# Attention and experts on one core: where the biases of queries, keys and router logits are added, and how attention's output product is multiplied

## The chip, the cores and the metric

One Trainium2 chip, one core of it. The time is device microseconds (us) of one launch, the median of three runs.

## What is computed

A transformer layer over 16 sequences of 256 tokens of width 256: causal self-attention, cross-attention to a context of the same size, and a mixture of eight experts (two for each token), each with a residual and a layer norm. All is fp32. Per attention:

```python
Q = (q_in @ wq + bq).reshape(Bq, Sq, H, HD)          # H = 16 heads, HD = 16
Kp = (k_in @ wk + bk).reshape(Bq, Sk, H, HD)
V = (v_in @ wv + bv).reshape(Bq, Sk, H, HD)
scores = jnp.einsum('bqhd,bkhd->bhqk', Q, Kp) / jnp.sqrt(jnp.float32(HD))
a = jax.nn.softmax(scores, axis=-1)
o = jnp.einsum('bhqk,bkhd->bqhd', a, V).reshape(Bq, Sq, Dm)
return o @ wo + bo
...
router_weights = jax.nn.softmax(xf @ rw + rb, axis=-1)
```

## The kernel before, in words

`attention_program` (L83 to L895) runs first, then routing (L966), the experts and the combination (L1471), which the change doesn't touch. Attention works on 32 items: items 0 to 15 are self-attention of the 16 sequences, 16 to 31 cross-attention. It is a pipeline written out by hand. Each engine runs the same loop over cycles c from -5 to 35 (`CYCLES`, L207), and in a cycle over eight slots p = 0 to 7, one for each pair of heads. In cycle c the kernel transposes the input of item c+4 (`turn`), projects queries, keys and values of item c+3 (`proj`), takes the scores and row maxima of item c+1 (`smax`), the weights, their exponentials and the products with the values of item c (`now`), finishes item c-1 (`fin`) and normalizes item c-2 (`norm`). For cross items the router's logits of item c-3 follow. Engines meet only through semaphores; each runs its instructions in the order in which they are written.

A product of two fp32 matrices is made in one of two ways. `split_product` (L647) makes three matmuls for each 128 rows of contraction, from operands kept as a high part (rounded to fp32r) and a low part (the rest, also fp32r): high by high, high by low, low by high. ScalarE writes a high part (Copy), VectorE the low part (value less high). A plain fp32 matmul shows as two records in the trace.

What the change touches, engine by engine:

- **TensorE** (L642 to L895). In every slot it issues `scores` of the pair (L661: waits until VectorE has reduced the pair before, as there is one score bank), then `weights` (L687: waits for ScalarE's exponential of the pair before), then other work. Slot 0: the logits of a cross item (L796 to L802: for each of 2 tiles a fp32 matmul of one row of ones by the bias rb, then two of x2t by the router weights, all 8 columns wide), row maxima transposed, the last values, and the first half of the queries. Slot 1: the second half of the queries and the first half of the keys. Slot 2: the transposes of heads (`head_rows`), the second half of the keys. `project` (L752) begins each of these four halves with a matmul that has 2 rows of contraction, bias (high and low part) by a row of ones (L758), and goes on with `split_product`. Slot 3: waits for the low part of the queries (L836, because the values go to the same bank), projects the values, multiplies the first weights by values, transposes the heads. Slot 4: values' second half, row maxima. Slot 5: transposes the input of `turn` (L861, into the bank from which ScalarE copies `ot`), then the output product o @ wo: 4 plain fp32 matmuls (L871, 8 records). Slots 6 and 7: values, transposes.
- **ScalarE** (L417 to L523). In each slot first the exponential of the pair. Then in slot 0 the negated maxima and the copy of the logits (L487), in slot 2 the high part of the queries (`high_part`, L459, one Copy of 128x512), in slot 3 that of the keys, in slot 4 the copy `ot` of the transposed heads (L499), in slot 5 values, in slot 6 the high part of the input.
- **VectorE** (L525 to L640). In each slot first the maximum over the pair's scores (L549, L553). Then in slot 0 `divide`, in slot 1 the statistics of the norm, in slot 2 the low part of the queries (`low_part`, L577) and the second `divide`, in slot 3 the low part of the keys, in slot 6 `y` (L631, output product and residual) and the low part of the input.
- **SyncE's queue** (L215) issues the loads at the start in the order of L261 to L281, among them the biases (L266), then the copies of the bias parts into rows (L276); it writes queries and keys to a scratch in DRAM (`write_bounce`, L245) and reads them back in the layout of the heads (`read_stack`, L252).
- Weights are split at the start (`halve` L421, `split` L529), two ahead of the loop and four in cycles -3, -1, 2 and 3. The weights of the output product are not split.

Of the kernel before, what the change touches and what calls it, by code (L numbers as in the profile page):

```python
# [12 lines left out]
P = 128  # L13
# [69 lines left out]
def attention_program(nc, x, ctxt, sa, ca, ln1, ln2, router, tables, out):  # L83
# [3 lines left out]
    with stack:  # L87
# [16 lines left out]
        names = ["sq", "sk", "sv", "cq", "ck", "cv"]  # L104
        biased = ["sq", "sk", "cq", "ck"]
        w_hi = {n: sb(f"w_{n}_hi", [P, DC, D], F32R) for n in names}
        w_lo = {n: sb(f"w_{n}_lo", [P, DC, D], F32R) for n in names}
        w_o = {n: sb(f"w_{n}", [P, DC, D]) for n in ("so", "co")}
        bias_in = sb("bias_in", [len(biased), D])
        bias_high = sb("bias_high", [len(biased), D], F32R)  # L110
        bias_low = sb("bias_low", [len(biased), D], F32R)

        bias_rows = sb("bias_rows", [P, D], F32R)
        one_rows = sb("one_rows", [P, S], F32R)
# [4 lines left out]
        rb_sb = sb("rb_sb", [1, E])  # L119
# [11 lines left out]
        staged = [x_in[5], x_in[6], c_in[0], c_in[1], c_in[0], c_in[1]]  # L131
        staging = [0, 1, 2, 3, 2, 3]
        landing = [1, 1, 1, 1, 2, 2]
# [19 lines left out]
        ot = sb("ot", [P, DC, S])  # L153
# [20 lines left out]
        ld_w, w_split, w_halved = [sem(f"ld_w{k}") for k in range(4)], sem("w_split"), sem("w_halved")  # L174
        ld_bias, ld_rows, ld_wo, const_made = sem("ld_bias"), sem("ld_rows"), sem("ld_wo"), sem("const_made")
        ones_made, ones_placed, const_copied = sem("ones_made"), sem("ones_placed"), sem("const_copied")
        one_rows_made, bias_halved, bias_split, bias_placed = (sem(n) for n in ("one_rows_made", "bias_halved", "bias_split", "bias_placed"))
# [16 lines left out]
        dve_tr, dve_y = sem("dve_tr"), sem("dve_y")  # L194
        dve_stats, dve_mean = sem("dve_stats"), sem("dve_mean")
        pool_res, pool_eps, pool_rstd, pool_z = sem("pool_res"), sem("pool_eps"), sem("pool_rstd"), sem("pool_z")
        pe_x2t, pe_lg, act_x2t, act_lg = sem("pe_x2t"), sem("pe_lg"), sem("act_x2t"), sem("act_lg")
# [18 lines left out]
        def _(eng):  # L216
            def load_weight(k):
                eng.dma_start(staged[k][:, :, :], w_dram[names[k]].rearrange("(a p) n -> p a n", p=P)).then_inc(ld_w[staging[k]], 16)

            def load_x(it):  # L220
# [3 lines left out]
                if it in (5, 6):  # L224
                    eng.wait_ge(w_split, it - 4)
                if is_cross(it):
# [37 lines left out]
            for k, n in enumerate(biased):  # L264
                for i in range(DC):
                    eng.dma_start(bias_in[k:k + 1, i * P:(i + 1) * P].rearrange("o (g d) -> o g d", d=HD),  # L266
                                  b_dram[n].rearrange("(o g c d) -> c o g d", o=1, c=DC, d=HD)[i]).then_inc(ld_bias, 16)
            load_weight(3)
# [13 lines left out]
            for c in CYCLES:  # L282
# [17 lines left out]
                if c == 0:  # L300
                    for k in (4, 5):
                        eng.wait_ge(w_split, k - 1)
                        load_weight(k)
# [1361 lines left out]
```

## Time and profile before

| | us |
|---|---|
| median of three runs (lowest, highest) | 1428.33 (1426.49, 1432.58) |
| the profiled execution's own time | 1442.61 |
| its span, first to last instruction | 1440.8 |
| TensorE, VectorE, ScalarE busy in the span | 1293.4, 912.9, 861.6 |
| mean granted TensorE clock | 0.922 of full speed |

Attention takes about the first 844 us, routing some 50, the experts about 490, the combination the last 50. The profile's timeline lists single instructions with their start, their duration, the engine, the source line, output and inputs, and in brackets how long the engine had been idle and what released it. A matmul's end is modelled, so what a matmul costs the engine is read from start to start. The granted clock is 1.00 at 2.4 GHz and 0.50 at 1.2 GHz.

### The profile page before, as it was taken

The page shows a single profiled execution, that of the slowest core. Times are in us where ns is not written, and L with a number is a line of the kernel's source. Part 1 is how long each engine was busy: PE and PEld are TensorE (multiplying, and loading weights), DVE is VectorE, ACT ScalarE, POOL GpSimd, SP SyncE. Part 2 cuts the span into 40 slices and gives each one's busy share as a digit, 9 for nine tenths or more (in the row PEclk, how much of TensorE's full clock was granted, in tenths as well). Part 3 has the DMA queues.
Part 4 walks back from the last instruction along what each step waited for, and adds up shares of the span by engine and source line. Part 5 has one row for each costly group of instructions (what it writes and reads, how often), then busy time and mean ns, then how long its engine had stood idle before and what let it go on. Part 6 is the DMA issues. An engine that isn't in the chain of part 4 may idle for free. (4 is left out here: it accounts for less than half of the span.)

```text
span 1440.8 us, 33134 instructions
## 1 busy us (share of the span) xinstructions
PE 1293.4 (90%) x11719; PEld 1073.6 (75%) x11719; DVE 912.9 (63%) x1585; ACT 861.6 (60%) x1674; POOL 573.7 (40%) x802
## 2 busy tenths in 40 slices
PE   5689999999999999999999822999999999999955
PEld 4567777777776677777775522999999999999933
DVE  1245655556567655664666247788888888788635
ACT  1134444444545644554555402899999999899835
POOL 3003334243243324232242416255555555455348
PEclk9569999999999987997997855899999999999988
DMA  3776767768778665675753004876777777677355
GB/s 105 155 158 133 140 144 147 139 141 157 157 166 156 154 126 116 144 134 131 140 118 54 24 18 136 285 238 233 235 234 234 234 236 229 224 235 230 108 182 183
DMA packets 169528, 234.55 MB, mean 163 GB/s; under 512 B 19794, under 2 KB 129874, under 8 KB 169426
## 3 DMA queue, kind: packets, MB, share of 16 engines
q1 hardware_dynamic: 159378, 204.30, 56.5%
q0 software_dynamic: 10048, 28.85, 6.6%
q8 instruction: 69, 1.13, 0.4%
q14 instruction: 33, 0.27, 0.1%
HBM read 175.97 MB, written 56.39 MB: 161 GB/s over the span
## 5 line engine op out<-in xcount | busy, mean ns | idle before, releaser
L442 ACT ACTIVATE probs<-t_bank 128x768 f32<-128x768 f32 (+1 forms) x256 | 235.1, 918 | 348.7 <-PE t_bank L710 195.0
L549 DVE TENSOR_REDUCE maxima<-s_bank 128x4 f32<-128x1024 f32 x128 | 156.5, 1223 | 134.5 <-PE s_bank L673 134.5
L1409 DVE TENSOR_TENSOR wl<-w_raw,wh 128x512 fp32r<-128x512 f32 x312 | 215.3, 692 | 23.6 <-ACT wh L1375 2.9
L553 DVE TENSOR_REDUCE maxima<-s_bank 128x6 f32<-128x768 f32 x128 | 122.5, 957 | 143.5 <-PE s_bank L683 143.5
L1375 ACT ACTIVATE wh<-w_raw 128x512 fp32r<-128x512 f32 x312 | 198.6, 638 | 6.6 <-PEq L970 6.6
L1451 PE MATMUL h_bank<-xh,wh 128*128 128x256 f32 x624 | 180.6, 289 | 1.5 <-DVE xl L1413 1.5
L1451 PE MATMUL h_bank<-xl,wh 128*128 128x256 f32 x624 | 177.3, 284 | 0.0
L1451 PE MATMUL h_bank<-xh,wl 128*128 128x256 f32 x624 | 176.8, 283 | 0.0
L1433 PE MATMUL y_bank<-wh,hl 128*128 128x256 f32 x624 | 176.2, 282 | 0.0
L1433 PE MATMUL y_bank<-wh,hh 128*128 128x256 f32 x624 | 175.9, 282 | 0.2 <-DVE hl L1403 0.2
L1433 PE MATMUL y_bank<-wl,hh 128*128 128x256 f32 x624 | 175.6, 281 | 0.0
L1403 DVE TENSOR_TENSOR hl<-h,hh 128x256 fp32r<-128x256 f32 x312 | 132.9, 426 | 60.9 <-ACT h L1365 55.8
L1365 ACT ACTIVATE hh<-h_bank,b_sb 128x256 fp32r<-128x256 f32 x312 | 149.6, 479 | 34.5 <-PE h_bank L1451 25.7
L1365 ACT ACTIVATE h<-h_bank,b_sb 128x256 f32<-128x256 f32 x312 | 148.6, 476 | 0.0
L393 POOL TENSOR_TENSOR var_eps<-mean_var,eps 128x2 f32<-128x2 f32 x32 | 6.2, 195 | 350.2 <-DVE mean_var L615 350.2
L726 PE MATMUL av_bank<-probs,v_aug 128*32 128x256 f32 (+1 forms) x2048 | 129.5, 372 | 0.0
L1451 PEld LDWEIGHTS h_bank<-xh,wh 128*128 128x128 f32 x624 | 120.5, 193 | 1.9 <-issue 1.9
L1451 PEld LDWEIGHTS h_bank<-xl,wh 128*128 128x128 f32 x624 | 120.6, 193 | 0.0
L1433 PEld LDWEIGHTS y_bank<-wh,hh 128*128 128x128 f32 x624 | 120.0, 192 | 0.6 <-DVE hl L1403 0.6
L1451 PEld LDWEIGHTS h_bank<-xh,wl 128*128 128x128 f32 x624 | 120.5, 193 | 0.0
L1433 PEld LDWEIGHTS y_bank<-wl,hh 128*128 128x128 f32 x624 | 117.4, 188 | 0.0
L1433 PEld LDWEIGHTS y_bank<-wh,hl 128*128 128x128 f32 x624 | 117.4, 188 | 0.0
(263 smaller groups left out, 2991.9 us busy)
## 6 DMA issues: line engine op xcount, KB each, us to landing
w_raw<-in_L_xattn_e_w_dram SPq DMA_DIRECT2D x78, 1024.0 KB, 5.5
q_stack<-qk_bounce SPq DMA_DIRECT2D x64, 256.0 KB, 4.4
k_stack<-qk_bounce SPq DMA_DIRECT2D x64, 256.0 KB, 7.1
qk_bounce<-q_hi SPq DMA_DIRECT2D x32, 256.0 KB
qk_bounce<-q_lo SPq DMA_DIRECT2D x32, 256.0 KB
qk_bounce<-k_hi SPq DMA_DIRECT2D x32, 256.0 KB
qk_bounce<-k_lo SPq DMA_DIRECT2D x32, 256.0 KB
q_stack<-qk_bounce SPq DMA_DIRECT2D x64, 128.0 KB, 4.8
```

The lines of the kernel that those rows point to most:

```text
L393: g.tensor_tensor(var_eps[:, :], mean_var[j][:, :, 1], eps[:, :], ALU.add).then_inc(pool_eps, 1)
L442: a.activation(probs[g % 2][:, 2 * (p % 2):2 * (p % 2) + 2].rearrange("p h a s -> p h (a s)")[:, :, 0:cols], t_bank[:, :].rearrange("p (h ...
L549: v.tensor_reduce(maxima[s][:, :, half, :, i].rearrange("p q c -> p c q"), s_bank[:, :].rearrange("p (c q k) -> p c q k", c=2, q=ST), axis ...
L553: v.tensor_reduce(maxima3[s][:, :, half, :, i].rearrange("p q c -> p c q"), s_bank[:, :].rearrange("p (c n) -> p c n", c=2)[:, :, 0:3 * P] ...
L726: last = pe.matmul(av_bank[VW * hh:VW * hh + VW, S * (g % 2) + q0:S * (g % 2) + S], v_aug[k][:, t, GH * g + hh, :], pr, start=(t == 0), st ...
L1365: last = a.activation(to[j % HS][:, :], h_bank[j % HB][:, 0:BLK], ACT.Gelu, bias=b1_sb[j2][:, j:j + 1])
L1375: a.activation(piece(wh[near.parity], j), piece(w_raw[near.parity], j), ACT.Copy).then_inc(act_w, 1)
L1403: v.tensor_tensor(hl[j % HS][:, :], h[j % HS][:, :], hh[j % HS][:, :].bitcast(F32), ALU.subtract).then_inc(dve_hl, 1)
L1409: v.tensor_tensor(piece(wl[near.parity], j), piece(w_raw[near.parity], j), piece(wh[near.parity], j).bitcast(F32), ALU.subtract).then_inc( ...
L1433: last = pe.matmul(y_bank[b.parity][t // 2][:, t % 2 * D:(t % 2 + 1) * D], l[m % HS][:, ts], r, start=(m == 0 and n == 0 and t % 2 == 0), ...
L1451: last = pe.matmul(h_bank[j % HB][:, 0:BLK], l[p][:, cols], r[p][:, a, :], start=(n == 0), stop=(n == 3 * DC - 1))
```

## The change

The biases of queries and keys leave TensorE. They are loaded as columns (one value for each partition) and added twice: by ScalarE where it writes the high part (now two Identity activations of 128x256 with a bias column in place of one Copy of 128x512), and by VectorE where it writes the low part (now two instructions of 128x256: value plus bias column, less high part). The logits' bias is added by VectorE as it moves them out of PSUM, in slot 1; ScalarE's copy and TensorE's two matmuls with the row of ones go. The output product becomes a `split_product`: wo is split like the other weights (two more splits, in cycles -2 and -1, and the later ones move to cycles 2, 3 and 6), ScalarE's copy gives `ot_hi`, and VectorE writes `ot_lo` in slot 4. TensorE waits for `ot_lo` ahead of the transposes of slot 5 and of the product. At the start 8 loads of bias rows and 8 copies of their parts go, and 8 loads of bias columns come.

```diff
+            def load_bias(n):
+                for i in range(DC):
+                    eng.dma_start(qk_bias[n][:, i:i + 1], b_dram[n].rearrange("(g c d) -> c g d", c=DC, d=HD)[i],
+                                  allow_slow_non_contiguous=True).then_inc(ld_bias, 16)
...
+                if it == 4:
+                    eng.wait_ge(w_split, 5)
+                    eng.wait_ge(pe_bv, 1)
...
-            for k, n in enumerate(biased):
-                for i in range(DC):
-                    eng.dma_start(bias_in[k:k + 1, i * P:(i + 1) * P].rearrange("o (g d) -> o g d", d=HD),
-                                  b_dram[n].rearrange("(o g c d) -> c o g d", o=1, c=DC, d=HD)[i]).then_inc(ld_bias, 16)
-            load_weight(3)
+            for n in ("sq", "sk"):
+                load_bias(n)
+            for k in (3, 4):
+                load_weight(k)
...
-            eng.wait_ge(bias_split, 1)
-            for k in range(len(biased)):
-                for part, t in enumerate((bias_high, bias_low)):
-                    eng.dma_start(bias_rows[32 * k + part:32 * k + part + 1, :].bitcast(F32),
-                                  t[k:k + 1, :].bitcast(F32)).then_inc(bias_placed, 16)
+            for n in ("cq", "ck"):
+                load_bias(n)
...
...
+                if it == 0:
+                    eng.wait_ge(ld_bias, 16 * DC * len(qk_bias))
...
-                a.activation(proj_hi[q][:, :, :].rearrange("p c t -> p (c t)"), misc[bk][:, :], ACT.Copy).then_inc(high, 1)
+                bias = qk_bias[("c" if is_cross(it) else "s") + q]
+                for i in range(DC):
+                    last = a.activation(proj_hi[q][:, i, :], misc[bk][:, i * S:(i + 1) * S], ACT.Identity, bias=bias[:, i:i + 1])
+                last.then_inc(high, 1)
...
-                        if there(norm - 1) and is_cross(norm - 1):
-                            it = norm - 1 - B
-                            eng.wait_ge(pe_lg, it + 1)
-                            a.activation(tables.lg[:, it * ST:(it + 1) * ST, :],
-                                         misc[0][:, S:S + ST * E].rearrange("p (t e) -> p t e", e=E), ACT.Copy).then_inc(act_lg, 1)
...
-                            a.activation(ot[:, :, :].rearrange("p c t -> p (c t)"), misc[0][:, :], ACT.Copy).then_inc(act_ot, 1)
+                            a.activation(ot_hi[:, :, :].rearrange("p c t -> p (c t)"), misc[0][:, :], ACT.Copy).then_inc(act_ot, 1)
...
-                v.tensor_tensor(proj_lo[q][:, :, :].rearrange("p c t -> p (c t)"), misc[bk][:, :],
-                                proj_hi[q][:, :, :].rearrange("p c t -> p (c t)").bitcast(F32), ALU.subtract).then_inc(ready, 1)
+                bias = qk_bias[("c" if is_cross(it) else "s") + q]
+                for i in range(DC):
+                    last = v.scalar_tensor_tensor(
+                        out=proj_lo[q][:, i, :], in0=misc[bk][:, i * S:(i + 1) * S], scalar=bias[:, i:i + 1],
+                        in1=proj_hi[q][:, i, :].bitcast(F32), op0=ALU.add, op1=ALU.subtract)
+                last.then_inc(ready, 1)
...
+                    if p == 1 and there(norm - 1) and is_cross(norm - 1):
+                        it = norm - 1 - B
+                        eng.wait_ge(pe_lg, it + 1)
+
+                        wait(eng, act_m, 2 * done(now))
+                        v.tensor_tensor(tables.lg[:, it * ST:(it + 1) * ST, :],
+                                        misc[0][:, S:S + ST * E].rearrange("p (t e) -> p t e", e=E),
+                                        rb_row[:, :].unsqueeze(1).to_broadcast([P, ST, E]), ALU.add).then_inc(dve_lg, 1)
...
+                    if p == 4 and there(fin):
+                        eng.wait_ge(act_ot, done(fin))
+                        v.tensor_tensor(ot_lo[:, :, :].rearrange("p c t -> p (c t)"), misc[0][:, :],
+                                        ot_hi[:, :, :].rearrange("p c t -> p (c t)").bitcast(F32), ALU.subtract).then_inc(dve_ot, 1)
...
-                at = 32 * biased.index(w + q)
-                pe.matmul(dst, bias_rows[at:at + 2, i * P:(i + 1) * P], one_rows[at:at + 2, :], start=True, stop=False)
...
-                                pe.matmul(dst, ones_row[0:1, 0:P], rb_sb[:, :], start=True, stop=False)
                                 for i in range(DC):
-                                    last = pe.matmul(dst, x2t[:, i, t * P:(t + 1) * P], rw_sb[:, i, :], start=False, stop=(i == DC - 1))
+                                    last = pe.matmul(dst, x2t[:, i, t * P:(t + 1) * P], rw_sb[:, i, :],
+                                                     start=(i == 0), stop=(i == DC - 1))
...
-                            wait(eng, act_ot, done(fin))
+                            wait(eng, dve_ot, done(fin))
...
-                            wo = w_o["co" if is_cross(fin) else "so"]
+                            if fin == 0:
+                                eng.wait_ge(w_split, 5)
+                            eng.wait_ge(dve_ot, done(fin))
+                            n = "co" if is_cross(fin) else "so"
                             for t in range(ST):
-                                for i in range(DC):
-                                    last = pe.matmul(misc[2][:, t * D:(t + 1) * D], ot[:, i, t * P:(t + 1) * P], wo[:, i, :],
-                                                     start=(i == 0), stop=(i == DC - 1))
+                                last = split_product(
+                                    misc[2][:, t * D:(t + 1) * D],
+                                    lambda a: ot_hi[:, a, t * P:(t + 1) * P], lambda a: ot_lo[:, a, t * P:(t + 1) * P],
+                                    lambda a: w_hi[n][:, a, :], lambda a: w_lo[n][:, a, :])
```

## Rows read from the trace of the kernel before

**Rows 1.** Table by windows, 200 to 300 us: busy us and instructions of each engine, clock, DMA.

```profile
200.00:300.00 100.00, 96.44 (x1171) 74.22 (x1172) 57.03 (x97) 47.34 (x78) 39.11 (x52) 1.00 0.72 144
```

**Rows 2.** Timeline of VectorE: the `y` of consecutive items, two self, three cross.

```profile
256.19 0.68 DVE L631 TENSOR_TENSOR y<-misc,x_in 128x512 f32<-128x512 f32 x1
...
278.49 0.68 DVE L631 TENSOR_TENSOR y<-misc,x_in 128x512 f32<-128x512 f32 x1
...
631.99 0.68 DVE L631 TENSOR_TENSOR y<-misc,x_in 128x512 f32<-128x512 f32 x1
...
655.77 0.68 DVE L631 TENSOR_TENSOR y<-misc,x_in 128x512 f32<-128x512 f32 x1
...
686.83 0.68 DVE L631 TENSOR_TENSOR y<-misc,x_in 128x512 f32<-128x512 f32 x1
```

**Rows 3.** Table by windows, within the last of these cycles: same columns as rows 1.

```profile
660.00:670.00 10.00, 10.00 (x50) 6.92 (x51) 3.21 (x8) 2.35 (x5) 1.04 (x3) 0.52 0.78 134
```

**Rows 4.** Timeline of TensorE, a self cycle, slot 2: the keys' second half.

```profile
266.69 0.38 PE L758 MATMUL misc<-one_rows,bias_rows 2*128 2x256 f32 x1
...
267.00 0.38 PE L651 MATMUL misc<-xt_hi,w_sk_hi 128*128 128x256 f32 x1
...
267.22 0.28 PE L651 MATMUL misc<-xt_lo,w_sk_hi 128*128 128x256 f32 x1
267.34 0.28 PE L651 MATMUL misc<-xt_hi,w_sk_lo 128*128 128x256 f32 x1
```

**Rows 5.** Timeline of the same cycle: the queries' parts and the values' first matmul.

```profile
266.98 0.59 ACT L464 ACTIVATE q_hi<-misc 128x512 fp32r<-128x512 f32 x1
...
267.60 0.69 DVE L582 TENSOR_TENSOR q_lo<-misc,q_hi 128x512 fp32r<-128x512 f32 x1 [0.79 <-ACT q_hi L464]
...
268.77 0.39 PE L651 MATMUL misc<-w_sv_hi,xt_hi 128*128 128x256 f32 x1
```

**Rows 6.** Timeline of a cross cycle: the same three instructions.

```profile
620.64 0.59 ACT L464 ACTIVATE q_hi<-misc 128x512 fp32r<-128x512 f32 x1
...
621.27 0.69 DVE L582 TENSOR_TENSOR q_lo<-misc,q_hi 128x512 fp32r<-128x512 f32 x1 [0.62 <-ACT q_hi L464]
...
622.03 0.38 PE L651 MATMUL misc<-w_cv_hi,ct_hi 128*128 128x256 f32 x1
```

**Rows 7.** Timeline among the experts, two activations with a bias column, back to back.

```profile
1049.76 0.48 ACT L1365 ACTIVATE hh<-h_bank,b_sb 128x256 fp32r<-128x256 f32 x1
...
1050.13 0.47 ACT L1365 ACTIVATE h<-h_bank,b_sb 128x256 f32<-128x256 f32 x1
```

**Rows 8.** Groups of VectorE: busy us, mean ns of one, idle before.

```profile
L1606 DVE SCALAR_TENSOR_TENSOR y_last<-got,weight,y 128x256 f32<-128x256 f32 x16 | 7.6, 476 | 19.4 <-PE y L1594 19.4
...
L610 DVE BATCH_NORM_STATS2 stats<-y 128x6 f32<-128x256 f32 x64 | 23.8, 414 | 0.0
```

**Rows 9.** Timeline, slots 4 and 5: a self item's product; a cross item's `ot` and after.

```profile
275.18 1.89 PE L871 MATMUL misc<-w_so,ot 128*128 128x256 f32 x8
...
602.50 0.59 ACT L499 ACTIVATE ot<-misc 128x512 f32<-128x512 f32 x1
...
604.08 1.23 DVE L549 TENSOR_REDUCE maxima<-s_bank 128x4 f32<-128x1024 f32 x1 [1.56 <-PE s_bank L673]
...
604.20 0.66 PE L658 MATMUL misc<-ident,x_in 128*128 128x128 f32 x4
```

**Rows 10.** Timeline of TensorE, a cross cycle: first logit bias, maxima after the logits.

```profile
611.61 0.38 PE L799 MATMUL misc<-rb_sb,ones_row 1*128 1x8 f32 x2
...
613.25 0.38 PE L739 MATMUL misc<-ident,maxima 128*8 128x128 f32 x2
```

**Rows 11.** Timeline of the start: SyncE's queue twice, TensorE's first scores.

```profile
10.82 0.60 SPq L276 DMA_DIRECT2D bias_rows<-bias_high  x1
...
31.67 0.61 SPq L249 DMA_DIRECT2D qk_bounce<-q_hi  x1
...
52.38 0.58 PE L677 MATMUL s_bank<-k_stack,q_stack 48*128 48x256 f32 x2 [6.88 <-DMA k_stack<-qk_bounce]
```

## What the change does to the time, predicted before it was run

> **What bounds the kernel now.** I read first the table by windows, for how busy each engine is in a stage: in self-attention TensorE is busy 96.4 us of 100, VectorE 57, ScalarE 47, the DMA engines 0.72 of the time, at full clock [rows 1]. So attention runs at TensorE's pace, unless it waits in places that the modelled matmul ends hide. Second, the timeline at one instruction that comes once a cycle, `y`: a self cycle lasts 278.49 - 256.19 = 22.30 us, a cross cycle with logits 655.77 - 631.99 = 23.78, and one of them 686.83 - 655.77 = 31.06 [rows 2]. Within the last the granted clock is 0.52, half speed, with TensorE busy throughout [rows 3]. Ten cycles carry logits and projections together; three of them in this execution are long, by 7.3 us (31.06 - 23.78), so the clock is a second cost that TensorE's own work doesn't explain. Third, the timeline inside the slots that the change touches, from start to start of matmuls, and what ScalarE and VectorE do meanwhile. The experts, routing and combination are not touched and stand at zero.
>
> **The bias matmuls, off TensorE.** One takes 267.00 - 266.69 = 0.31 us to the next start, although a plain matmul of the same width takes 267.34 - 267.22 = 0.12; the first after it takes 0.22 [rows 4]. I take the 0.22 as staying, because a matmul of full height follows one of 49 or 64 rows there too, and 0.31 as going. Four a cycle: one in slot 0, two in slot 1, one in slot 2. The first three stand ahead of nothing but more TensorE work: 0.93 us a cycle. If a matmul that is removed leaves its switch behind, 0.12 goes for each; that is the lower end, and the third rival.
>
> **The queries' parts, and what becomes of the fourth.** In slot 2 ScalarE writes `q_hi` in 0.59 us, VectorE `q_lo` in 0.69, and in slot 3 TensorE waits for that before the values. In the self cycle `q_lo` ends at 268.29 and the values start at 268.77, 0.48 us of slack [rows 5]; in the cross cycle it ends at 621.96 and they start at 622.03, so 0.07 us is all the reaction and there is no slack [rows 6]. Now ScalarE has two activations with a bias column. The pair among the experts has just this form: starts 0.37 apart, the last 0.47 long, together 0.84, so 0.25 more [rows 7]. VectorE has two instructions with a scalar column: 0.476 us alone; back to back such instructions save about 0.04 each (23.8 / 64 = 0.37 against 0.414), so some 0.86 and 0.17 more [rows 8]. The chain grows by 0.42. Its ends: 0.05, were ScalarE's pair as fast as one Copy and VectorE's halves as short as the 0.37; and 0.63, with no overlap (0.96 - 0.59 and 0.95 - 0.69). I take 0.42, because its rows have the form. The chain hangs on the exponential of slot 2, hence on slot 2's weights, which the fourth bias matmul comes behind. So the values start, against slot 2's weights, 0.42 - 0.48 + 0.07 = 0.01 later in a self cycle and 0.42 later in a cross cycle. The fourth 0.31 is lost, and TensorE stands for 0.3 us (self) and 0.7 us (cross) ahead of the values. By the Trainium skill (ScalarE: Activation LUTs, "What ACT_TABLE_LOAD costs") an activation with a bias column takes 280 ns and 0.833 ns an element, with 93 ns of overlap between two, which speaks against splitting one Copy in two. That is an estimate of 0.89 us for the pair and would put the time 1.4 us up; the rows' 0.84 is a measured duration and decides. The keys' parts grow alike, but TensorE asks for them a slot later, behind values; that cover is over 1 us. What is queued behind the longer pairs: on ScalarE the next exponential, on VectorE the second division and slot 3's maximum, which allows slot 4's scores. Slot 4 starts later itself by the wait, so I cost them at nothing; without that cover it would be 0.2 us a cycle.
>
> **The output product.** Before: eight records, 1.89 us with the last 0.38 long, a step of 0.216 [rows 9], 1.72 in all. After: twelve steps of 0.12 [rows 4] or a little less (0.116), 1.39 to 1.44. 0.33 goes. The bounds are nothing and 0.43 (1.72 less eleven steps). TensorE now waits for `ot_lo` instead of `ot`: ScalarE ends `ot` at 603.09, VectorE would write `ot_lo` in 0.69 to 603.8, while it sits idle 1.56 us before 604.08, and TensorE reaches the transposes at 604.20 [rows 9]. Hidden, with 0.4 us to spare. If that cover goes, it costs the 0.33 again; the maximum queued behind it on VectorE would then be late too.
>
> **The logits.** From the first bias record to the maxima behind the logits is 613.25 - 611.61 = 1.64 us [rows 10]. Twelve records become eight, all of full height: 0.22 and seven steps of 0.12 are 1.06, so 0.6 goes (ends: 0.55, a third by count, and 0.68, eight plain steps). VectorE's addition in slot 1 goes beside its 43% of idle time; TensorE asks for it in slot 2, behind scores that need slot 1's maximum anyway. Behind it are queued the statistics of the norm, for GpSimd, which has 60% idle [rows 1].
>
> **The start.** SyncE's queue issues without a gap from 10.82, where 8 copies of bias parts begin, to 31.67, where the first queries are written out; the first scores wait for that data until 52.38 [rows 11]. The 8 copies leave at 0.60 and a gap of 0.03 each: 5.1 us. The 8 loads of rows become 8 of columns, whose price no row shows: I take them as equal; between nothing gained and all 5.1 lost again. The two further splits fall into cycles -2 and -1, where ScalarE and VectorE mostly wait for DMA; SyncE's load of item 4 now waits for one of them, done ten us earlier by the order of the loop: nothing.
>
> **The sum.** 14 self cycles x (0.93 + 0.33 - 0.01) = 17.5; 4 cycles of cross work without logits x (0.93 + 0.33 - 0.42) = 3.4; 10 with logits x 1.44 = 14.4; two filling cycles at half clock, twice 0.93 each, 3.7; six emptying cycles, 6 x 0.6 of logits and 4 x 0.33 of product less twice 0.69 for an uncovered `ot_lo`, 3.5; start 5.1; in the three long cycles TensorE's part counts double over the half-clock stretch, about 1 each, 3. Together 50.6: the profiled execution's own 1442.6 becomes 1392. The median of the runs, 1428.3, lies 14.3 below that execution, as two long cycles fewer would make it (14.6), so two of the last term don't apply: 1428.3 - 48.6 = 1379.7. **I forecast 1380 us.**
>
> **Rivals.**
> - The clock falls more often. Nothing in the change is aimed at it. The falls come only where TensorE passes from transposes through the logits, and that stretch gets shorter, for fewer of them; but every cycle changes its length, so that the luck of ten cycles is drawn anew. Each costs 7.3. Two to six more: 1395 to 1424. Seven or more turn the sign, since 48.6 / 7.3 = 6.7; all ten, where the median run seems to have one, 1380 + 66 = 1446, **slower than before**. Against: seven of ten stayed at full clock [rows 2], and the self cycles, whose work is nearest to the shorter stretch, all did.
> - The chain of the queries is short after all (0.05): TensorE keeps the fourth 0.31 in 14 cycles and loses 0.05 instead of 0.42 in the other 14: 9.7 less, 1370. Against: rows 7 and 8.
> - The switch between heights stays when the bias matmul goes, and moves to its neighbour: each of three saves 0.12, 0.19 x 3 x 28 = 16 less gained, 1396. For it: 0.31 is far above 0.12 and only a switch explains it. Against: two switches became one, and the 0.22 of the first full matmul is already in the count. The Trainium skill (TensorEngine Tiling, "Key Properties") says that a change of tiling mode drains TensorE; the 0.31 agrees.
> - `ot_lo` is late: the 0.33 are eaten and some 0.3 more in 28 cycles, 1398. This is also the way in which the change wouldn't do what it says.
> - VectorE's maximum over the single score bank sets the pace, and attention hardly moves: start and emptying only, about 1416. For it: slots 6 to 0 do wait on it. Against: TensorE at 96% [rows 1].
>
> **How the numbers follow.** Forecast 0.48; short chain 0.13; switch stays 0.12; two to six more falls 0.12, seven or more 0.05; late `ot_lo` 0.05; VectorE's pace 0.05. The range takes in the chain's short end with a fall fewer (1364) and three falls more, or switch and start together, at 1405; outside are VectorE's pace, the many falls and half of the few, 0.16. A measurement of this kernel tells about 0.5% from no change, 7.1 us. Slower by more than that needs eight falls: 0.04. Within it are six or seven falls and the worst of VectorE's pace: 0.04. Faster: 0.92.
>
> **What would show it.** `y` every 21.05 us in self cycles and 22.35 in cross cycles with logits; the values' first matmul 0.07 us behind `q_lo` in both kinds, and named as waiting for it; twelve matmuls in 1.4 us and no wait on `ot_lo`; the first scores near 47 us; long cycles counted by their clock. I am wrong if self cycles shorten by less than 0.9 or more than 1.6, if TensorE waits elsewhere than ahead of the values, or if half-clock stretches outnumber three.

## The result, and the profile after

| us | before | after |
|---|---|---|
| median (lowest, highest) of 4 runs each | 1430.45 (1426.49, 1448.84) | 1363.60 (1362.58, 1369.08) |
| the profiled execution's own time | 1442.61 | 1363.81 |
| its span | 1440.8 | 1361.6 |
| mean granted TensorE clock | 0.922 | 0.944 |

The ratio is 0.9549, with a 95% interval of 0.9509 to 0.9590. In a later set of runs the changed kernel had 1366.30 us beside 1441.98 for the one before (ratio 0.9477, 0.9401 to 0.9552). So the change takes 4.5% to 5.2%, some 67 to 76 us. I had forecast 1380 us, 48.6 less than the 1428.3 on record then.

**Windows, as [rows 1] and [rows 3].** The first row is the same stretch of self-attention. The second lies in the cross stage, where the kernel before had 0.52 in the clock column.

```profile
200.00:300.00 100.00, 94.25 (x1250) 75.78 (x1251) 65.72 (x123) 52.81 (x93) 41.30 (x55) 1.00 0.76 152
...
660.00:670.00 10.00, 9.67 (x103) 7.17 (x102) 7.28 (x9) 7.36 (x12) 1.64 (x3) 1.00 0.65 175
```

TensorE fell from 96.4 to 94.3 us busy of 100: it now waits a little more. The clock is 1.00 in both.

One wait of TensorE is as it was: slot 0's scores stand for VectorE's maximum of the pair before, in a self cycle 0.89 us before and after (the first row is the kernel before), in a cross cycle 0.34 and 0.33.

```profile
258.77 0.38 PE L677 MATMUL s_bank<-k_stack,q_stack 48*128 48x256 f32 x2 [0.89 <-DVE maxima L553]
...
239.35 0.39 PE L684 MATMUL s_bank<-k_stack,q_stack 48*128 48x256 f32 x2 [0.89 <-DVE maxima L548]
```

**`y`, as [rows 2]**, on VectorE's timeline: two consecutive items of self-attention, three of cross-attention.

```profile
299.53 0.68 DVE L638 TENSOR_TENSOR y<-misc,x_in 128x512 f32<-128x512 f32 x1
...
320.43 0.68 DVE L638 TENSOR_TENSOR y<-misc,x_in 128x512 f32<-128x512 f32 x1
...
643.33 0.68 DVE L638 TENSOR_TENSOR y<-misc,x_in 128x512 f32<-128x512 f32 x1
...
665.39 0.68 DVE L638 TENSOR_TENSOR y<-misc,x_in 128x512 f32<-128x512 f32 x1
...
687.07 0.68 DVE L638 TENSOR_TENSOR y<-misc,x_in 128x512 f32<-128x512 f32 x1
```

A self cycle is now 20.90 us (22.30 before), a cross cycle with logits 22.06 and the last 21.68 (23.78 and 23.39 before). None between items 17 and 27 is longer than 22.28; the kernel before had 29.55, 31.06 and 31.06 there.

**Where in the cycle it went.** I took the first scores of each slot from TensorE's timeline, in one self and one cross cycle of each kernel, and worked out the lengths by subtraction (slots 1 and 2 below are, for the self cycle after, 244.73 - 242.23 and 246.89 - 244.73):

| slot, us | self before | self after | cross before | cross after |
|---|---|---|---|---|
| 0 (logits in the cross cycle; first half of the queries) | 3.17 | 2.88 | 4.89 | 3.88 |
| 1 (second half of the queries, first of the keys) | 3.29 | 2.50 | 3.10 | 2.30 |
| 2 (transposes, second half of the keys) | 2.67 | 2.16 | 2.49 | 1.97 |
| 3 (the values wait for the low part of the queries) | 3.14 | 3.66 | 3.16 | 4.07 |
| 5 (output product) | 3.19 | 2.87 | 2.99 | 2.68 |

Slots 4, 6 and 7 are the same within 0.02. The columns add up to 1.39 us less in a self cycle and 1.73 in a cross cycle with logits; from `y` to `y` it is 1.39 (22.31 to 20.92, the mean of the 13 cycles) and 1.72 (23.78 to 22.06).

**TensorE in slots 1 and 2 after**, as [rows 4]: the queries' last matmul, the keys' first two, the next slot's scores, and in slot 2 the transposes with the first two matmuls behind them.

```profile
243.80 0.28 PE L658 MATMUL misc<-xt_hi,w_sq_lo 128*128 128x256 f32 x1
243.92 0.28 PE L658 MATMUL misc<-xt_hi,w_sk_hi 128*128 128x256 f32 x1
244.03 0.29 PE L658 MATMUL misc<-xt_lo,w_sk_hi 128*128 128x256 f32 x1
...
244.73 0.39 PE L684 MATMUL s_bank<-k_stack,q_stack 48*128 48x256 f32 x2
...
245.59 0.66 PE L755 MATMUL misc<-ident,heads_t 128*128 128x128 f32 x4
246.01 0.36 PE L658 MATMUL misc<-xt_hi,w_sk_hi 128*128 128x256 f32 x1
246.21 0.28 PE L658 MATMUL misc<-xt_lo,w_sk_hi 128*128 128x256 f32 x1
...
246.89 0.39 PE L684 MATMUL s_bank<-k_stack,q_stack 48*128 48x256 f32 x2
```

And the same place in slot 1 before, with the bias matmul between queries and keys:

```profile
263.81 0.28 PE L651 MATMUL misc<-xt_hi,w_sq_lo 128*128 128x256 f32 x1
264.02 0.38 PE L758 MATMUL misc<-one_rows,bias_rows 2*128 2x256 f32 x1
264.33 0.38 PE L651 MATMUL misc<-xt_hi,w_sk_hi 128*128 128x256 f32 x1
264.56 0.28 PE L651 MATMUL misc<-xt_lo,w_sk_hi 128*128 128x256 f32 x1
```

From the queries' last matmul to the keys' second it was 264.56 - 263.81 = 0.75 us and is 244.03 - 243.80 = 0.23. Of the 0.52, only 0.31 is the bias matmul's own step; the rest is the step into it, 0.21 where the plain one is 0.12, and the one behind it, 0.23 in place of 0.11. In slot 2, likewise, the transposes need 0.42 to the next start (246.01 - 245.59); before it was 0.59, to the bias matmul at 266.69 of [rows 4].

**The queries' chain after**, as [rows 5] for the self cycle and [rows 6] for the cross cycle.

```profile
246.47 0.83 ACT L469 ACTIVATE q_hi<-misc,b_sq 128x256 fp32r<-128x256 f32 x2
...
247.34 0.88 DVE L579 SCALAR_TENSOR_TENSOR q_lo<-misc,b_sq,q_hi 128x256 fp32r<-128x256 f32 x2 [1.03 <-ACT q_hi L469]
...
248.27 0.38 PE L658 MATMUL misc<-w_sv_hi,xt_hi 128*128 128x256 f32 x1 [0.45 <-DVE q_lo L579]
...
587.75 0.83 ACT L469 ACTIVATE q_hi<-misc,b_cq 128x256 fp32r<-128x256 f32 x2
...
588.62 0.88 DVE L579 SCALAR_TENSOR_TENSOR q_lo<-misc,b_cq,q_hi 128x256 fp32r<-128x256 f32 x2 [0.85 <-ACT q_hi L469]
...
589.55 0.38 PE L658 MATMUL misc<-w_cv_hi,ct_hi 128*128 128x256 f32 x1 [0.85 <-DVE q_lo L579]
```

The values' first matmul stands 0.05 us behind the end of `q_lo` in both (247.34 + 0.88, 588.62 + 0.88) and is named as waiting for it, 0.45 and 0.85 us. ScalarE's pair takes 0.83, VectorE's 0.88.

**The logits after**, on TensorE's timeline, as [rows 10]: the first of them and the maxima behind them.

```profile
580.55 1.06 PE L807 MATMUL misc<-rw_sb,x2t 128*128 128x8 f32 x8
581.47 0.38 PE L746 MATMUL misc<-ident,maxima 128*8 128x128 f32 x2
```

The logits take 0.92 us (1.64 before).

**The output product after**, as [rows 9], on the timeline of a self cycle: the two parts, the transposes ahead of it, its first two matmuls, and the next scores.

```profile
252.29 0.59 ACT L494 ACTIVATE ot_hi<-misc 128x512 fp32r<-128x512 f32 x1
...
252.92 0.69 DVE L629 TENSOR_TENSOR ot_lo<-misc,ot_hi 128x512 fp32r<-128x512 f32 x1 [0.79 <-ACT ot_hi L494]
...
254.21 0.66 PE L665 MATMUL misc<-ident,x_in 128*128 128x128 f32 x4
254.62 0.36 PE L658 MATMUL misc<-w_so_hi,ot_hi 128*128 128x256 f32 x1
254.82 0.28 PE L658 MATMUL misc<-w_so_lo,ot_hi 128*128 128x256 f32 x1
...
256.21 0.39 PE L684 MATMUL s_bank<-k_stack,q_stack 48*128 48x256 f32 x2
```

`ot_lo` is done at 253.61, 0.6 us ahead of the transposes at 254.21, which wait for nothing; in the cross cycle it is 0.4 us. From the product's start to the next scores it is 1.59.

**The start**, as [rows 11]: the queries are written out 5.48 us earlier, the first scores come 4.91 earlier.

```profile
26.19 0.61 SPq L252 DMA_DIRECT2D qk_bounce<-q_hi  x1
...
47.47 0.58 PE L684 MATMUL s_bank<-k_stack,q_stack 48*128 48x256 f32 x2 [6.92 <-DMA k_stack<-qk_bounce]
```

**The books.** Of the 79.2 us by which the profiled spans differ, 11.1 went up to the first `y` (122.33 to 111.22; the start and the filling of the pipeline), 18.0 over the 13 self cycles behind it (1.39 each), 4.3 over the four cycles to item 17, 37.3 over the ten to item 27 (10 x 1.72 and 20.1 of clock), 7.9 over the last four (the emptying), 0.6 behind them.

### The profile page after: what moved, and what is told of

Same layout as the page of the kernel before. It is cut to its first block and busy times, and to the rows that moved or that the text cites. A ratio compares the mean times of both kernels' runs of the same rounds, so it can differ in the third digit from the quotient of the medians.

```text
span 1361.6 us, 33183 instructions
## 1 busy us (share of the span) xinstructions
PE 1185.2 (87%) x11655; PEld 1013.0 (74%) x11655; DVE 941.7 (69%) x1700; ACT 875.4 (64%) x1724; POOL 571.6 (42%) x801
## 5 line engine op out<-in xcount | busy, mean ns | idle before, releaser
L733 PE MATMUL av_bank<-probs,v_aug 128*32 128x256 f32 (+1 forms) x2048 | 124.3, 360 | 0.0
```

Of the source, the lines that this page charges most:

```text
L733: last = pe.matmul(av_bank[VW * hh:VW * hh + VW, S * (g % 2) + q0:S * (g % 2) + S], v_aug[k][:, t, GH * g + hh, :], pr, start=(t == 0), st ...
```

## Experiments

Each kernel differs from the one before or the changed one by the edit whose main lines are shown; "..." stands for lines left out. Times are medians of 4 runs. They come from several sets, and the changed kernel itself had 1363.60 us in one and 1366.30 in another, so 3 us between sets say nothing; cycles and slots are read from one profiled execution of each kernel. A fall is a stretch at half the clock, counted between items 17 and 27 by the cycles that are longer than their neighbours.

**1. Biases of queries and keys alone** (the kernel before, with this part of the change)

```diff
-                pe.matmul(dst, bias_rows[at:at + 2, i * P:(i + 1) * P], one_rows[at:at + 2, :], start=True, stop=False)
...
+                    last = a.activation(proj_hi[q][:, i, :], misc[bk][:, i * S:(i + 1) * S], ACT.Identity, bias=bias[:, i:i + 1])
...
+                    last = v.scalar_tensor_tensor(
+                        out=proj_lo[q][:, i, :], in0=misc[bk][:, i * S:(i + 1) * S], scalar=bias[:, i:i + 1],
+                        in1=proj_hi[q][:, i, :].bitcast(F32), op0=ALU.add, op1=ALU.subtract)
...
```

> The kernel before with only the biases of queries and keys moved (columns, ScalarE pair, VectorE pair, no bias matmuls, no copies at the start). My theory: the step of a bias matmul is 0.42 us where it stood between two products of full height (slot 1, q to k) and 0.31 elsewhere, the fourth (slot 2) is lost to the chain of the queries' parts, so a self cycle falls from 22.30 to about 21.25 us and y of item 0 comes about 10 us earlier than the 122.33 of before; in all 42 to 45 us under the kernel before. Rival, the terms as predicted: 21.38 per self cycle, y of item 0 earlier by 8, in all 35 to 38 us. Rival, that the end of the half-clock stretches is owed to this part: the trace shows none of the three long cross cycles (29.8, 31.0, 29.8 us), and the whole is 50 us or more under.

1402.93 us, before 1436.05 in the same set, ratio 0.9747 (0.9683 to 0.9810). Self cycles take 21.24, 1.07 less, as expected; a cross cycle with logits 23.10, 0.68 less. The first `y` came at 115.19, 7.1 earlier and not 10; what the changed kernel has beyond that may come with its new order of loads, or with the clock, which is at half for much of the filling. Six cycles carry a fall: this part didn't end them. The whole is 33 us below the kernel before, not 42. How far the falls account for the 9 that are missing can't be told from medians: in the profiled executions, 37.2 us apart, they cost some 15 us here and 20 before, and 3 us of what is missing there are the first `y`.

**2. The logits' bias alone**

```diff
-                                pe.matmul(dst, ones_row[0:1, 0:P], rb_sb[:, :], start=True, stop=False)
...
+                        v.tensor_tensor(tables.lg[:, it * ST:(it + 1) * ST, :],
+                                        misc[0][:, S:S + ST * E].rearrange("p (t e) -> p t e", e=E),
+                                        rb_row[:, :].unsqueeze(1).to_broadcast([P, ST, E]), ALU.add).then_inc(dve_lg, 1)
...
```

> The kernel before with only the logits' bias moved from TensorE to VectorE. As predicted 0.6 us for each of 10 cross cycles, 6 us in all (1430 to 1424); after a second look 0.72 each, 7 us, and the cross cycles with logits at 23.0 to 23.1 us instead of 23.78. If the half-clock stretches of the cross stage belong to the logits' two 1-row matmuls (the rival on the clock), no cycle above 25 us is left and the trace loses a further 20 us.

1406.49 us, ratio 0.9773 (0.9711 to 0.9834): 30 us for two tiny matmuls a cycle. Cycles with logits take 23.05, 0.73 less; that explains 7 us. The rival on the clock holds: between items 17 and 27 no fall is left, which is 20 us in the profiled execution.

**3. The output product in one part again** (the changed kernel)

```diff
-                                last = split_product(
-                                    misc[2][:, t * D:(t + 1) * D],
-                                    lambda a: ot_hi[:, a, t * P:(t + 1) * P], lambda a: ot_lo[:, a, t * P:(t + 1) * P],
-                                    lambda a: w_hi[n][:, a, :], lambda a: w_lo[n][:, a, :])
+                                for i in range(DC):
+                                    last = pe.matmul(misc[2][:, t * D:(t + 1) * D], ot[:, i, t * P:(t + 1) * P], w_o[n][:, i, :],
+                                                     start=(i == 0), stop=(i == DC - 1))
...
```

> The changed kernel with the output product in one part again (4 plain float32 matmuls of 128x512, one copy of the attended heads, no low part). Theory: the product costs 0.25 to 0.33 us more in each of 32 cycles (1.72 to 1.83 us from its start to the next scores, where the changed kernel has 1.60), and nothing else moves: 8 to 11 us slower than the changed kernel, about 1373. Rival, ot_lo's subtraction is what delays the products in the changed kernel: then this one is no slower, 1364.

1373.28 us, 9.7 above the changed kernel's 1363.60. Self cycles take 21.24, cross cycles 22.37, each 0.31 more, and all of it is in slot 5 (3.18 where the changed kernel has 2.87). `ot_lo` delays nothing.

**4. Is it the matmul or its height, the rows of contraction?** (the kernel before; the biases of queries and keys are left out, one product is counted twice)

```diff
-                pe.matmul(dst, bias_rows[at:at + 2, i * P:(i + 1) * P], one_rows[at:at + 2, :], start=True, stop=False)
+                pe.matmul(dst, w_hi[w + q][:, 0, i * P:(i + 1) * P], hi[:, 0, :], start=True, stop=False)
```

> The kernel before with each bias matmul of 2 rows replaced by one of 128 rows (the high weight times the high activations once more; the biases of queries and keys are left out and a product is doubled). Theory: the 0.31 us step is a switch between heights of the tile and not the matmul, so the step falls to 0.12 us where the neighbour is of full height, and the 0.39 us first matmul that follows loses its extra: per self cycle 3 x 0.31 + 0.42 becomes 4 x 0.12 to 0.22, 0.5 to 0.8 us less, and the kernel is 14 to 24 us faster than before at unchanged order. Rival, any extra matmul costs what this one did: no difference from before (within 0.3%).

1409.11 us, ratio 0.9804 (0.9743 to 0.9865). The same place in slot 1, on this kernel's timeline; the second row is the matmul that stands where the bias was:

```profile
252.44 0.28 PE L651 MATMUL misc<-xt_hi,w_sq_lo 128*128 128x256 f32 x1
252.56 0.28 PE L757 MATMUL misc<-xt_hi,w_sk_hi 128*128 128x256 f32 x1
252.68 0.28 PE L651 MATMUL misc<-xt_hi,w_sk_hi 128*128 128x256 f32 x1
```

As many matmuls as before, and a self cycle of 21.17 instead of 22.31: 1.14 less, more than the 0.5 to 0.8 that I had expected. Each costs its plain 0.12. In slots 0 to 2 this kernel has 3.00 + 2.72 + 2.28 = 8.00 us, the one before 9.13, the changed one 7.54. So of the 1.59 us that leave these slots with the bias matmuls, 0.46 is the four matmuls and 1.13 the change of height: with the same number of matmuls it goes.

**5 and 6. What makes the clock fall: two matmuls more among the logits**, of one row and of full height (the changed kernel; the results are overwritten, so these matmuls only take time)

```diff
                                 dst = misc[0][:, S + t * E:S + (t + 1) * E]
+                                pe.matmul(dst, ones_row[0:1, 0:P], rb_row[0:1, :], start=True, stop=True)
```

> The changed kernel with a 1-row float32 matmul (128x8, the row of ones by the logits' bias) put back ahead of each of the two groups of the logits; its result is overwritten, so it only takes TensorE's time. Theory: it is these matmuls that bring the half-clock stretches of the cross stage. Then cross cycles with logits take 22.8 us at the full clock (22.06 + 0.73) and the granted clock falls at least twice between items 17 and 27, each fall costing 1.5 to 7.3 us: 7 us and 4 to 20 more, about 1378. Rival: the falls came from the kernel's whole pace or from the 2-row matmuls; then no fall, and 1371.

1399.68 us. Cycles at full clock take 22.78, 0.72 more; six of ten carry a fall, four of 1.5 us and two of 3.0. The whole is 36 us above 1363.60, far more than I had expected; in the profiled executions 30.6 more: 19.2 in these ten cycles, 6.9 in the emptying.

```diff
                                 dst = misc[0][:, S + t * E:S + (t + 1) * E]
+                                pe.matmul(dst, x2t[:, 0, t * P:(t + 1) * P], rw_sb[:, 0, :], start=True, stop=True)
```

> The same with a full-height float32 matmul (the first of the group once more, overwritten) in place of the 1-row one. If the height is what costs, each of the two costs one more step of the logits' matmuls, 0.05 to 0.1 us, 1 to 2 us in all, no fall of the clock, 1365. If any further matmul in that place costs the same, 7 us as before and the falls as in the run with one row.

1387.88 us, 24.3 above the changed kernel. Of what I expected, "no fall" failed, and so did "the same cost". The one cycle at full clock takes 22.71 where the changed kernel has 22.28 (one cycle of its ten is longer by 0.21), so each matmul costs 0.22, against 0.36 for one of one row; and nine of ten cycles carry a fall, the most of all kernels. On this kernel's timeline it is 1.36 us from the first of the logits to the maxima behind them:

```profile
588.05 0.39 PE L806 MATMUL misc<-rw_sb,x2t 128*128 128x8 f32 x2
...
589.41 0.38 PE L746 MATMUL misc<-ident,maxima 128*8 128x128 f32 x2
```

And the table by windows of the same stretch (columns as in [rows 1]; the clock is the last but two):

```profile
587.00:589.50 2.50, 2.19 (x21) 2.01 (x22) 2.12 (x4) 2.02 (x4) 0.00 (x0) 1.00 1.07 188
589.50:591.00 1.50, 1.50 (x19) 0.51 (x16) 0.44 (x2) 0.37 (x1) 0.00 (x0) 0.68 1.18 183
591.00:592.50 1.50, 1.50 (x9) 1.17 (x6) 0.00 (x0) 0.60 (x1) 0.00 (x0) 0.50 1.16 110
592.50:594.00 1.50, 1.50 (x12) 1.14 (x11) 0.31 (x1) 0.07 (x1) 0.00 (x0) 0.69 1.15 145
594.00:596.00 2.00, 2.00 (x20) 1.83 (x19) 1.92 (x7) 0.95 (x1) 0.00 (x0) 1.00 1.16 153
```

The clock falls right behind the logits and is back at full by 594. TensorE is counted as busy all through the logits and the fall; the 0.31 us that it is idle in the first row lie ahead of the scores at 587.31, a wait that the kernels before and after have there too (0.34 and 0.33). So it isn't the height.

In the kernel before the same place looks like this, in the cycle that runs to 686.83: the last logits, the maxima behind them, and the windows.

```profile
660.34 1.02 PE L801 MATMUL misc<-rw_sb,x2t 128*128 128x8 f32 x4
661.22 0.59 PE L739 MATMUL misc<-ident,maxima 128*8 128x128 f32 x2
...
660.00:665.00 5.00, 5.00 (x30) 3.04 (x31) 1.07 (x3) 1.33 (x4) 0.00 (x0) 0.54 1.15 155
665.00:670.00 5.00, 5.00 (x22) 3.88 (x22) 2.13 (x5) 1.02 (x1) 1.04 (x3) 0.50 0.42 113
670.00:675.00 5.00, 5.00 (x25) 4.00 (x23) 2.32 (x4) 1.51 (x2) 4.84 (x6) 0.50 0.00 0
```

0.54 over the first five us means half clock from about 660.4 on, among the last logits; it lasts to 677.4. The fall of run 6 lasts from 590.0 to 593.4 and costs 1.5 us, this one 17 us and costs 7.3. All 31 falls between items 17 and 27, in all profiles, begin 1.0 to 3.3 us after the first logits' matmul of their cycle, nine of them before the last one.

**7. The chain without its growth** (the changed kernel, parts of queries and keys by one instruction of 128x512 each; leaves the biases of queries and keys out)

```diff
-                for i in range(DC):
-                    last = a.activation(proj_hi[q][:, i, :], misc[bk][:, i * S:(i + 1) * S], ACT.Identity, bias=bias[:, i:i + 1])
-                last.then_inc(high, 1)
+                a.activation(proj_hi[q][:, :, :].rearrange("p c t -> p (c t)"), misc[bk][:, :], ACT.Copy).then_inc(high, 1)
...
```

> The changed kernel with the high and low parts of queries and keys each written by one instruction of 128x512 instead of two of 128x256; leaves the biases of queries and keys out. Theory: the chain of the queries' parts sets the values' start, so the 0.45 us (self) and 0.85 us (cross) wait ahead of the values shrinks by the pair's excess (0.24 on ScalarE, 0.18 on VectorE, 0.42 together) and most of it reaches the cycle: 0.35 to 0.42 us a cycle over 31 cycles, 11 to 13 us faster than the changed kernel, 1351. Rival: the keys' parts or the maxima hold the next slot anyway, so that less than half of it arrives: 1358 or more.

1352.35 us, 11.3 less than the changed kernel. Self cycles take 20.50, cross cycles 21.63, 0.42 and 0.43 less, and all of it is in slot 3 (3.24 and 3.65). The growth of the chain costs just that, in both kinds of cycle.

**8. The high part of the queries ahead of slot 2's exponential**

```diff
-                    if p == 2 and there(proj):
+                    if p == 1 and there(proj):
                         high_part(proj, "q", 1, pe_q, act_q)
```

> The changed kernel with ScalarE's high part of the queries moved ahead of slot 2's exponential (from behind it). TensorE's projection of the queries is done at 243.9 + 0.28 us in the cycle looked at, ScalarE is idle from 244.02 to 245.76, so the pair is hidden there, and VectorE's low part starts right behind the maximum of slot 2 (246.3 instead of 247.34). Theory: the wait ahead of the values vanishes in both stages: 0.45 x 13 + 0.5 x 4 + 0.85 x 10 us, 16 us faster than the changed kernel, 1348. Rival: the next maximum on VectorE or the exponential becomes what TensorE waits for in slot 3 or 4, and less than half arrives: 1356 or more.

1344.92 us, ratio to the kernel before 0.9357 (0.9284 to 0.9430): 18.7 below the changed kernel, and the fastest of all. Only the order on ScalarE differs. On this kernel's timeline:

```profile
240.47 0.84 ACT L469 ACTIVATE q_hi<-misc,b_sq 128x256 fp32r<-128x256 f32 x2
...
242.57 0.87 DVE L579 SCALAR_TENSOR_TENSOR q_lo<-misc,b_sq,q_hi 128x256 fp32r<-128x256 f32 x2
...
244.12 0.39 PE L658 MATMUL misc<-w_sv_hi,xt_hi 128*128 128x256 f32 x1
```

The high part is made in slot 1 and `q_lo` ends at 243.44, 0.7 us before the values; they wait for nothing. Slot 3 is back at 3.15 and 3.17, the lengths of the kernel before. Self cycles take 20.42, cross cycles 21.14.

**9. The same two matmuls elsewhere in the cycle** (as run 6, but in slot 1)

```diff
                     if p == 1 and there(proj):
+                        if there(norm - 1) and is_cross(norm - 1):
+                            for t in range(ST):
+                                pe.matmul(misc[1][:, S:S + E], x2t[:, 0, t * P:(t + 1) * P], rw_sb[:, 0, :], start=True, stop=True)
                         project(proj, "q", 1, 1, pe_q)
```

> The changed kernel with the same two extra full-height float32 matmuls (128x8) per cross cycle with logits as in the run with full rows, but in slot 1, ahead of the second half of the queries' projection, instead of among the logits; overwritten results. If a fall of the clock is owed to the length of the run of small products in one place (after the transposes of slot 7, the logits), it does not come here: cycles of 22.7 us, no half-clock stretch between items 17 and 27, 6 to 7 us slower than the changed kernel. If it is the amount of small products in a cycle, wherever they stand, the falls come as before: cycles of about 24.0 us, 20 us slower or more.

1372.01 us, 5.7 above the changed kernel of this set. The cycle is 22.51, 0.44 more just as in run 6, but no cycle between items 17 and 27 carries a fall. What decides there is where the matmuls stand. The first cycle of the emptying does carry one (21.29 us at a clock of 0.76, 17.67 in the changed kernel); in the emptying falls come in nearly every profile, with two more matmuls or without.

**10. The changed kernel again**, unaltered

> The changed kernel once more, unaltered, on the chip of this set, so that the others have it beside them: 1363 to 1366 us, self cycles of 20.93 and cross cycles of 22.06 us with no half-clock stretch between items 1 and 27.

1366.30 us. Cycles as expected, but for one: 23.80 where its first profile has 22.28, a fall of 1.52. So the expectation of no fall failed, and the changed kernel isn't quite free of them.

**11. The low part early as well** (run 8, with VectorE's low part ahead of slot 2's maximum)

```diff
                 for p in range(SLOTS):
+                    if p == 2 and there(proj):
+                        low_part(proj, "q", 1, act_q, dve_q)
                     if there(smax):
                         reduce_pair(smax, p)
...
```

> As the run with the queries early (high part ahead of slot 2's exponential), with VectorE's low part ahead of slot 2's maximum as well. TensorE no longer waited ahead of the values there, so an earlier low part can give nothing, and it puts slot 2's maximum 0.3 to 0.9 us later, for which the scores of slot 3 wait if they have less to spare than that (slot 2's maximum ended 242.66 and the scores of slot 3 began about 243.3). Expected: equal to the run with the high part alone (1345) or up to 0.3 us a cycle slower (1355). Rival: the keys' low part and the maxima behind it come earlier and shorten the cycle further, 1340 or less.

1352.35 us, 7.4 more than run 8 (measured in another set). Self cycles are the same 20.42. A cross cycle is 21.61, 0.47 more where I had allowed 0.3, all in slot 2, which ends in a wait of the next scores:

```profile
579.77 0.50 PE L679 MATMUL s_bank<-k_stack,q_stack 48*128 48x256 f32 x4 [0.40 <-DVE maxima L544]
```

VectorE's maximum of slot 2 is now queued behind the low part, and TensorE can't write the next scores until it is done.

## Why the prediction was right, and where it was off

The sign, the costs on the engines and the place of the new wait came out, the clock did not; the time is 16 us below the forecast, at the low edge of the range. That edge, 1364, stood for a short chain with one fall fewer. The chain wasn't short, so that the time lies just there is luck: other things that the sum had too small or left out came to as much. By its steps:

- **The queries' chain.** Right. The prediction had the values 0.01 later against slot 2's weights in a self cycle and 0.42 in a cross cycle. Slots 2 and 3 together went from 5.81 to 5.82 and from 5.65 to 6.04: 0.01 and 0.39. The growth of 0.42 is what run 7 takes back. So slot 2's bias matmul brought nothing, as said. The estimate of 0.89 for the pair from the figures of the Trainium skill (ScalarE: Activation LUTs, "What ACT_TABLE_LOAD costs") is a little high; the trace has 0.83.
- **The other three bias matmuls.** The term was 3 x 0.31 = 0.93; slots 0 and 1 lost 1.08. I had counted the 0.22 of the first full matmul as staying everywhere. That is true where matmuls of another shape stand ahead of it, the products with the values (128*32) in slot 0 and the scores (48 to 64 rows) in slot 1: it still takes 0.23 and 0.22 there. It is not true between queries and keys, where 0.21 + 0.31 + 0.23 became 0.12 + 0.11. It was to be read in the timeline before; I had looked at slot 2 alone. The rival that the switch stays is refuted by run 4: 1.13 of 1.59 was the switch, and it went. The Trainium skill (TensorEngine Tiling (Array Packing), "Key Properties") says that changing the tiling mode drains TensorE. The steps of 0.21, 0.31 and 0.23 around the 2-row matmul fit that, if a change of height is such a change; no run here shows a drain by itself.
- **The output product.** Predicted 0.33, measured 0.31 (run 3); `ot_lo` has the 0.4 us to spare that I saw in a cross cycle, and 0.6 in a self cycle.
- **The logits.** Predicted 0.6 a cycle, measured 0.73 (run 2): the eight records that stay take 0.92, not 1.06.
- **Start, filling, emptying.** The start's 5.1 is 4.9 in the trace; column loads cost what rows did (1.24 us a pair against 1.28). With the filling I had 8.8 and the trace has 11.1; the emptying gave 7.9 for 3.5. Both run largely at half the clock, and its stretches there differ from run to run: the first `y` of the unaltered changed kernel came at 111.22 in one profile and at 114.09 in another, only 1.1 ahead of run 1's 115.19. How much of the excess belongs to the change stays open.
- **The clock: the step that failed.** The sum kept the three falls, expecting that the ten cycles would draw their luck anew; chances stood only for more of them, and one fewer only widened the range. In its place: a part of the change ends them between items 17 and 27, the logits' bias, whose own price there is 7 us. Over the profiles of all kernels with two extra matmuls among the logits (the one before, runs 1, 4, 5, 6) 30 of 50 cycles carry a fall, over those without (after, runs 2, 3, 7 to 11) one of 80; each count is of one execution. The three long cycles of the kernel before were also not alike, as I had put them: 5.8, 7.3 and 7.3 us. In the profiled executions it is worth 20 of the 79 us. I had even written that the stretch through the logits gets shorter, "for fewer of them", and given that no number.

Put together, against the 50.6 of the prediction: 2.3 more up to the first `y` (11.1 for 8.8), 0.5 in the self cycles (18.0 for 17.5), 0.9 in the next four (4.3 for 3.4), 19.9 in the ten with logits (37.3 for 14.4 + 3), 4.4 in the emptying, 0.6 behind: 28.6. Of the 19.9, 17.1 are the clock (20.1 for 3). The medians of the first set show 67 us in all and not 79, since its other runs of the kernel before were mostly faster than the profiled one; those of the last set show 76.

Run 8 shows what the change left: what it added ahead of the values, 0.52 and 0.91 us a cycle, goes with one line moved, since TensorE had the queries ready a slot before ScalarE took them.

## What to carry to other kernels

Before costing a matmul that goes, read the steps into and out of it at every place where it stands: a matmul of few rows between two of full height costs both switches, here 0.52 us for a step of 0.31. Where work moves to another engine, ask which instruction waits for its end and whether its input is ready earlier than that engine's order takes it; then move it ahead of what doesn't need to come first, but leave in place what releases a single buffer. And if cycles of one kernel differ by the granted clock, look at what stands ahead of the falls, because a term of 7 us may carry 20 of clock with it.

## What the runs showed of the hardware

- A switch of matmul height is most of what a 2-row matmul costs: 1.13 of 1.59 us a cycle for four; one of full height in its place costs 0.12 (run 4).
- Among plain fp32 matmuls of 8 columns, one more costs 0.22 at full height and 0.36 at one row (runs 5 and 6).
- The granted clock fell to half at or behind a run of these small matmuls, on a TensorE that the profile counts as busy: with 1.36 us of them in nine of ten cycles, with 1.64 in three to six of ten, with 0.92 in one of 80, and in none of ten where two more stood apart in slot 1 (between items 17 and 27; runs 5, 6, 9, 10). A fall costs by its length: 1.5 us for 3.4 us at half clock in run 6, 5.8 to 7.3 for 14 to 17 us in the kernel before; why they last so much longer there, I did not settle. The Trainium skill (TensorE: Matmul & The Clock Gate, "What's actually happening") says that the gate follows how busy TensorE has lately been. The profile's busy time can't show that for these falls, since it counts TensorE as busy through the logits.
